# A four-layer graph kernel on one core: the turn back of the first product in 32x64 tiles, and the masks split between two passes

## The chip, the cores and the metric

The kernel runs on one core of a Trainium2 chip. The metric is the device time of one execution in microseconds; the time shown is the median of three runs.

## The reference, cut to what matters

`adj` is a sparse 5120 x 5120 float32 matrix, `x` is 5120 x 64. Four layers follow each other, each with a residual and a layer norm:

```
e  = par*par*(diag[:,None]*x @ W) + x          # users / items with their own W
h  = adj @ (adj.T @ e);  x = LN(x + LN(h)*gamma + beta + x)             # layer 0
deg = adj.sum(0)+1; z = rsqrt(deg)[:,None]*(x@W1)
x  = LN(x + relu(rsqrt(deg)[:,None]*(adj.T @ z + z) + b1))              # layer 1
x  = LN(x + 1 - 0.1*x - 0.01*sum(x*(adj@x), 1))                         # layer 2
mask = adj != 0; w = 2**-(number of later nonzeros in the row), last 100 only
x  = LN(x + w @ (x@W3) + b3)                                            # layer 3
```

## The kernel before, in words

The kernel goes through `adj` twice, in 20 panels (`NP`) of 256 columns, and then runs a third stage that reads only masks. The first pass computes layer 0 and the degrees, the second pass computes layers 1 and 2 (the panels in the order 19, 18, 0, 1, ..., 17), and the third stage computes layer 3 from one-byte masks of `adj` that the first pass has written to HBM (`mask_t`). The first pass runs from about 32 to 405 us, the second from about 460 to 832 us.

One panel, in both passes (s = 0 or 1):

- **TensorE**, `first_half` (L474, matmul L465): 40 matmuls of 128x64 weights against 256 columns of `nat`, even blocks into partitions 0 to 63 of `tacc`, odd ones into 64 to 127. This is `adj.T @ e` turned, in two partial sums. Every float32 matmul is two records in the trace, so these are 80.
- **VectorE**, `turn_quads` (L956, L960): ten transposes in 32x32 blocks of `nat` into `quad` (`at`), eight ahead of `take` and two behind it. `take` (L951, L954) copies `tacc` to `tT`.
- **ScalarE**, `clear_tacc` (L736), writes zeros to `tacc` once `tT` is there.
- **TensorE**, `second_half` of the panel *before* (L526): `quad_adds` for c = 0 to 7 (L500, 32x64 tiles of the array, 64 matmuls into four banks of `hacc`); behind c = 3 stands `back_turned` (L481, L485) for the *present* panel: two matmuls of 128x128 against `ident` turn `tT` back into `tacc`. Then `extra_adds` (L505, L513), 64 matmuls of 32x64 against 128 columns, 128 records; ahead of them TensorE waits until `tacc` has been read and cleared a second time.
- **VectorE** adds the two halves: in the first pass L984, which gives `tv`; in the second pass `x2_of` (L1067, from L1071 to L1090), a chain of 13 short steps with a stretch on ScalarE in the middle (L830, L834), whose end is `tv`.
- **ScalarE** copies `tv` into the other quadrants (`spread`, L741), and in the first pass sums the degrees (L759).
- **VectorE**, first pass only, `masks` (L964, L968): four casts `quad != 0` into a staging buffer in `hT`, the first ahead of L984, three behind it. SyncE stores each (L279), 320 KB.
- **GpSimd**, second pass only: five short steps a panel as soon as `tv` is there (L396 to L410).
- **SyncE** loads each tenth of the next panel into `nat` (L275) once TensorE and VectorE are done with it.

VectorE works in program order. It begins the transposes of panel p when `extra_adds` of the panel two before have ended (`quad_used`), since `quad` has two buffers. TensorE needs the quads and the spread `tv` of panel p only behind `first_half` of panel p + 1.

Of the kernel before, what the change touches and what calls it, by code (L numbers as in the profile page):

```python
# [23 lines left out]
P = 128  # L24
F32 = mybir.dt.float32
# [18 lines left out]
def resnorm_kernel(nc, x, adj, W_u, diag_u, par_u, W_i, diag_i, par_i, gamma, beta, W1, b1, W3, b3, out):  # L44
# [21 lines left out]
    RB = RW // P  # L66
    LATE_DEG = 2
    assert N == NB * 2 * BANK and NP % 2 == 0 and NP >= 6 and 2 * F == P and RB * Q == K

# [7 lines left out]
    with ctx:  # L77
# [53 lines left out]

        hacc = ctx.enter_context(nc.psum_tensor("hacc", [P, NB * BANK], F32))
        tacc = ctx.enter_context(nc.psum_tensor("tacc", [P, BANK], F32))
        turn = [ctx.enter_context(nc.psum_tensor(f"turn{i}", [P, BANK], F32)) for i in range(2)]

# [14 lines left out]
        back_read = [tv_ready[0], sem("back_read1")]  # L150
        mask_made = sem("mask_made")
        quad_ready = [sem(f"quad_ready{s}") for s in range(2)]
        quad_used = [sem(f"quad_used{s}") for s in range(2)]
        tacc_clear = [sem(f"tacc_clear{s}") for s in range(2)]
        trep_ready = [sem(f"trep_ready{s}") for s in range(2)]
        deg_done = sem("deg_done")
# [73 lines left out]

        extra = [bank[:, EXTRA] for bank in (bank_of(NB - 1), turn[0], turn[1], tacc)]
        EXTRA_GROUP = [0, NB - 1]
        MAIN_K = [KB, 0]
# [19 lines left out]
        def _(sp):  # L253
# [40 lines left out]
            for i, w in enumerate((W1, W3)):  # L294
                load_weight(2 + i, w, in_late)
            with sp.Fori(0, NP - 1) as p:
                for grp in range(NG):
                    load_group(0, p, grp, (p + 1) * PW, p * NG)
                for m in range(NM):
                    wait_alone(sp, mask_made, p * NM + m + 1)  # L300
                    store_mask(p, m)
            for m in range(NM):
                sp.wait_ge(mask_made, (NP - 1) * NM + m + 1)
                store_mask(NP - 1, m)


            for grp in range(NG):
                load_group(1, 0, grp, (NP - 2) * PW, None)
            with sp.Fori(1, NP - 1) as p:
                for grp in range(NG):  # L310
                    load_group(1, p, grp, (p - 1) * PW, (p - 1) * NG)

# [127 lines left out]
        def _(pe):  # L440
# [33 lines left out]
            def first_half(s, p):  # L474

                pe.wait_ge(tacc_clear[s], 2 * p)
                for grp in range(NG):
                    pe.wait_ge(nat_in[grp], 16 * (p + 1) if s == 0 else 16 * (p + NP))
                    first_group(s, p, grp, False)

            def back_turned(s, p):  # L481

                pe.wait_ge(tacc_clear[s], 2 * p + 1)
                for j in range(JP):
                    last = mm(tacc[:, j * P:(j + 1) * P], tT[:, j * P:(j + 1) * P], ident[:, :],  # L485
                              start=False, stop=True, skip_group_check=True)
                last.then_inc(back_done[s], 1)
# [221 lines left out]
        def _(act):  # L709
# [52 lines left out]
            def first_panel(p, par_, n=C):  # L762

                act.wait_ge(tT_ready[0], p + 1)
                clear_tacc(0)
                act.wait_ge(tv_ready[0], p + 1)
                clear_tacc(0)
                spread(0, p, par_)
                degrees(p, par_, n)
# [32 lines left out]
            for m in range(NM):  # L802
                act.wait_ge(mask_out[m], 16 * NP)
            extra_out(0)
# [17 lines left out]
            def second_panel(p, par_):  # L822

                act.wait_ge(tT_ready[1], p + 1)
                clear_tacc(1)
                act.wait_ge(back_read[1], p + 1)
                clear_tacc(1)
# [14 lines left out]
            with act.Fori(1, NP // 2) as h:  # L842
                second_panel(2 * h, buf(1, 0))
                second_panel(2 * h + 1, buf(1, 1))
            extra_out(1)
            main_out(1, (2, 0))
# [41 lines left out]
        def _(dve):  # L888
# [74 lines left out]

            def masks(p, par_, m):  # L964

                if not (isinstance(p, int) and p == 0):
                    wait_alone(dve, mask_out[m], p * 16)
                V.tensor_scalar(mstage[m].rearrange("p (c k a) -> p c k a", c=2, k=K), quad[par_][:, 2 * m:2 * m + 2, :, :],  # L968
                                0.0, None, ALU.not_equal, saturate=False).then_inc(mask_made, 1)

            def first_panel(p, par_):

# [6 lines left out]
                wait_alone(dve, quad_ready[0], (p + 1) * NG)  # L979
                masks(p, par_, 0)  # L980
# [3 lines left out]
                V.tensor_reduce(tv[par_][:, :, :], tacc[:, 0:PW].rearrange("p (j h f) -> p j f h", j=JP, h=2), AX_X,  # L984
                                ALU.add).then_inc(tv_ready[0], 1)
                for m in range(1, NM):
                    masks(p, par_, m)

            first_panel(0, 0)
            dve.wait_ge(consts, 12)  # L990
            V.tensor_reduce(same_b, ident[:, :].rearrange("p (q b) -> p b q", q=Q), AX_X, ALU.add).then_inc(same_b_ready, 1)
            first_panel(1, 1)
            dve.wait_ge(in_late, 16 * 8)
            V.tensor_tensor(centerg[:, :].rearrange("p (n f) -> p n f", n=2), center[:, :].rearrange("p (n f) -> p n f", n=2),
                            over_n(rows[:, 0, :], 2), ALU.mult).then_inc(centerg_ready, 1)
            with dve.Fori(1, NP // 2) as h:
                first_panel(2 * h, 0)
                first_panel(2 * h + 1, 1)
            V.tensor_reduce(degq[:, NP - 1, LATE_DEG:C], quad[1][:, LATE_DEG:C, :, :].rearrange("p c k a -> p c (k a)"),
# [67 lines left out]
            def x2_of(p, par_, column_block):  # L1067
                y, negmean, ss = cy, sm[:, 0, 0:JP], sm[:, 1, 0:JP]
                sd, r0, u = (sm[:, i, 0:JP] for i in (3, 4, 5))
                dve.wait_ge(back_done[1], p + 1)  # L1070
                V.tensor_reduce(y, tacc[:, 0:PW].rearrange("p (j h f) -> p j f h", j=JP, h=2), AX_X,  # L1071
                                ALU.add).then_inc(back_read[1], 1)
# [22 lines left out]

            def second_panel(p, par_, column_block):
# [13 lines left out]
            second_panel(0, buf(1, 0), (NP - 1) * JP)  # L1110
            second_panel(1, buf(1, 1), (NP - 2) * JP)
            before = done[0]
            with dve.Fori(1, NP // 2) as h:
                done[0] = before + (2 * h - 2) * X2_LINKS
                second_panel(2 * h, buf(1, 0), (2 * h - 2) * JP)
                second_panel(2 * h + 1, buf(1, 1), (2 * h - 1) * JP)
            done[0] = before + (NP - 2) * X2_LINKS
# [145 lines left out]
```

## Time and profile before

| | us |
|---|---|
| median of 3 runs | 1161.15 (1159.22 to 1190.36) |
| the profiled execution | 1162.62 |
| its span, first to last instruction | 1160.9 |
| busy in the span: TensorE / VectorE / ScalarE / GpSimd | 1084.3 / 931.9 / 653.8 / 71.6 |
| DMA | 261.90 MB, 226 GB/s in the mean |

Rows below are lines of the profile of that execution. A timeline row is: start in us, duration in us, engine, line, operation, tile written <- tiles read, shapes, count of merged records, and in brackets the idle time of the engine ahead of it with what ended it. The "32*64" of a matmul is its weights, the next pair its moving operand.

### The profile page before, as it was taken

The page shows a single profiled execution, that of the slowest core. Times are in us where ns is not written, and L with a number is a line of the kernel's source. Part 1 is how long each engine was busy: PE and PEld are TensorE (multiplying, and loading weights), DVE is VectorE, ACT ScalarE, POOL GpSimd, SP SyncE. Part 2 cuts the span into 40 slices and gives each one's busy share as a digit, 9 for nine tenths or more (in the row PEclk, how much of TensorE's full clock was granted, in tenths as well). Part 3 has the DMA queues.
Part 4 walks back from the last instruction along what each step waited for, and adds up shares of the span by engine and source line. Part 5 has one row for each costly group of instructions (what it writes and reads, how often), then busy time and mean ns, then how long its engine had stood idle before and what let it go on. Part 6 is the DMA issues. An engine that isn't in the chain of part 4 may idle for free.

```text
span 1160.9 us, 40324 instructions
## 1 busy us (share of the span) xinstructions
PE 1084.3 (93%) x15357; PEld 649.5 (56%) x15357; DVE 931.9 (80%) x1555; ACT 653.8 (56%) x1680; POOL 71.6 (6%) x131
## 2 busy tenths in 40 slices
PE   7599999999999977899999999999879899999995
PEld 5256555555656554455565655556446565555553
DVE  5989999999999965777877878787479677677676
ACT  1568787787878763323232332323257678788684
POOL 1400000000000000101010110100111100000000
PEclk9889999999999988999999999999989899999998
DMA  8999999999999605688989898897550395444301
GB/s 237 302 328 337 352 353 354 346 355 348 355 355 351 202 4 159 223 284 264 299 264 309 257 297 278 268 298 240 113 115 1 78 216 118 92 91 91 69 1 23
DMA packets 267024, 261.90 MB, mean 226 GB/s; under 512 B 26284, under 2 KB 266964, under 8 KB 266964
## 3 DMA queue, kind: packets, MB, share of 16 engines
q1 hardware_dynamic: 266964, 261.16, 74.1%
q8 instruction: 31, 0.51, 0.2%
q14 instruction: 29, 0.24, 0.1%
HBM read 232.28 MB, written 27.53 MB: 224 GB/s over the span
## 4 chain that ended last, share of the span: by engine, by line
PE 85%; DVE 8%; ACT 2%; issue 2%; SPq 1%; DMA 1%; DVEq 0%; POOL 0%; ACTq 0%; POOLq 0%
PE tacc L465 28%; PE hacc L500 24%; PE hacc L646 8%; PE hacc L678 6%; PE hacc L680 6%; PE turn L513 3%; PE tacc L485 2%; PE hacc L513 2%; DVE at L960 2%; PE tacc L513 2%; DVE hT L968 1%; PE tacc L678 1%; PE tacc L680 1%; PE turn L444 1%; SPq L275 1%
## 5 line engine op out<-in xcount | busy, mean ns | idle before, releaser
L960 DVE STREAM_TRANSPOSE at<-nat 128x1024 f32<-128x1024 f32 x390 | 447.8, 1209 | 27.9 <-PE tacc L513 27.9
L465 PE MATMUL tacc<-nat,ez 128*64 128x256 f32 x3200 | 365.1, 387 | 16.3 <-ACT tacc L737 9.7
L465 PEld LDWEIGHTS tacc<-nat,ez 128*64 128x64 f32 x3200 | 233.8, 139 | 138.2 <-issue 20.0
L500 PE MATMUL hacc<-at,tv 32*64 32x512 f32 x1280 | 298.3, 597 | 0.0
L500 PE MATMUL hacc<-at,xT 32*64 32x512 f32 x3840 | 297.2, 597 | 1.1 <-issue 1.1
L1216 DVE CAST wr<-at 128x512 fp32r<-128x512 bf16 (+1 forms) x480 | 174.1, 399 | 69.3 <-ACT at L865 52.2
L865 ACT ACTIVATE at<-hacc 128x512 int16<-128x512 f32 x320 | 174.3, 597 | 69.6 <-PE hacc L680 69.2
L737 ACT ACTIVATE tacc<-ident 128x256 f32<-128x256 f32 x80 | 30.7, 384 | 302.1 <-DVE tT L954 149.1
L759 ACT ACTIVATE work<-at 128x1280 bf16<-128x1280 f32 x154 | 193.3, 1256 | 0.5
L500 PEld LDWEIGHTS hacc<-at,xT 32*64 32x64 f32 x3840 | 105.0, 132 | 122.0 <-issue 121.2
L748 ACT ACTIVATE xT<-tv 32x128 f32<-32x128 f32 x480 | 147.5, 307 | 37.2 <-DVE tv L1090 31.6
L646 PE MATMUL hacc<-wr,s 128*128 128x512 f32 (+1 forms) x480 | 134.8, 389 | 3.3 <-DVE wr L1216 3.3
L968 DVE TENSOR_SCALAR hT<-at 128x2560 fp8e4<-128x2560 f32 x80 | 125.9, 1616 | 5.8 <-DVE at L960 5.6
L500 PEld LDWEIGHTS hacc<-at,tv 32*64 32x64 f32 x1280 | 94.7, 132 | 20.1 <-issue 15.2
L678 PE MATMUL hacc<-nat,rest 128*128 128x512 fp8e4 x256 | 100.0, 390 | 0.0
L680 PE MATMUL hacc<-nat,upto 128*128 128x512 fp8e4 x256 | 98.2, 386 | 0.0
L646 PEld LDWEIGHTS hacc<-wr,s 128*128 128x128 f32 x480 | 80.2, 193 | 12.9 <-DVE wr L1216 4.2
L513 PE MATMUL turn<-at,xT 32*64 32x128 f32 x1920 | 82.8, 273 | 0.0
L513 PEld LDWEIGHTS turn<-at,xT 32*64 32x64 f32 x1920 | 77.4, 131 | 2.2 <-issue 2.2
L513 PE MATMUL hacc<-at,xT 32*64 32x128 f32 x960 | 72.9, 273 | 2.3 <-issue 2.3
L513 PE MATMUL tacc<-at,xT 32*64 32x128 f32 x960 | 73.3, 274 | 0.0
L865 ACT ACTIVATE at<-tacc 128x256 int16<-128x256 f32 x160 | 63.2, 395 | 0.0
(155 smaller groups left out, 1115.2 us busy)
## 6 DMA issues: line engine op xcount, KB each, us to landing
nat<-in_adj SPq DMA_DIRECT2D x390, 512.0 KB, 6.8
mask_t<-hT SPq DMA_DIRECT2D x80, 320.0 KB, 5.9
nat<-mask_t SPq DMA_DIRECT2D x64, 320.0 KB, 6.7
at<-mask_t SPq DMA_DIRECT2D x16, 320.0 KB, 10.4
xa<-in_x SPq DMA_DIRECT2D x5, 256.0 KB, 3.9
ez<-xb SPq DMA_DIRECT2D x16, 80.0 KB, 2.2
out_x<-xa SPq DMA_DIRECT2D x16, 80.0 KB, 2.0
W<-in_L_gnn_W_u SPq DMA_DIRECT2D x2, 16.0 KB, 2.3
```

The costliest lines, as they stand in the source:

```text
L465: return mm(tacc[h * F:(h + 1) * F, 0:PW], ez[:, k, :], nat[:, k, :], start=opens, stop=(k >= K - 2), skip_group_check=True)
L500: last = mm(hacc[h * F:(h + 1) * F, q * BANK:(q + 1) * BANK], x_of_quadrant(par_, q, x, j), cols[:, h, :, :], start=(first and c == 0), st ...
L513: last = mm(extra[q][h * F:(h + 1) * F, :], x_of_quadrant(par_, q, x, j), cols, start=(first and c == 0), stop=(last_panel and c == C - 1) ...
L646: mm(acc[c], s2[:, K - 1 - n, :], weights(n, c), start=(n == 0), stop=(n == K - 1), skip_group_check=True).then_inc(w_used, 1)
L678: mm(cnt[c], rest[:, :], mask[(n - 1) // KB][:, KB - 1 - (n - 1) % KB, cols], start=False, stop=False, skip_group_check=True)
L680: mm(cnt[c], upto[:, :], mask[n // KB][:, KB - 1 - n % KB, cols], start=(n == 0), stop=False, skip_group_check=True).then_inc(cnt_done, 1)
L748: last = nc.scalar.activation(trep[par_][q * QP:(q + 1) * QP, x, :, :], tv[par_][x * QP:(x + 1) * QP, :, :], copy)
L759: nc.scalar.activation(slot, quad[par_][:, c, :, :], copy, accum_out=degq[:, bass.ds(p, 1), c]).then_inc(deg_done, 1)
L865: nc.scalar.activation(wbits[c][n % 2], cnt[c], ACT.Relu).then_inc(bits_ready, 1)
L960: V.transpose(quad[par_][:, :, GK * grp:GK * (grp + 1), :].rearrange("p c k a -> p k c a"), nat[:, GK * grp:GK * (grp + 1), :].rearrange(" ...
L968: V.tensor_scalar(mstage[m].rearrange("p (c k a) -> p c k a", c=2, k=K), quad[par_][:, 2 * m:2 * m + 2, :, :], 0.0, None, ALU.not_equal, s ...
L1216: V.tensor_copy(weights(n, c), wbits[c][n % 2].bitcast(BF16)).then_inc(w_ready, 1)
```

## The change

There are two edits.

- `back_turned` no longer uses two 128x128 matmuls into `tacc`. It uses 16 matmuls of 32x64 weights (parts of `tT`) against a 32x32 part of `ident`, one row group of 32 partitions into each of the banks 4 to 7, at columns 384 to 447. `tacc` is cleared once a panel; the new region is cleared by `clear_back` once it has been read. The waits are re-counted.
- Of the 80 masks, 50 are made and stored in the first pass (masks 0, 1, 2 of the even panels, 0, 1 of the odd ones) and 30 in the second, from the quads that it makes again (mask 3 of the even ones, masks 2 and 3 of the odd ones). In the second pass one mask stands between the transposes and `x2_of`; every other panel has a second one behind `x2_of`.

```diff
+    EARLY = [[0, 1, 2], [0, 1]]
+    LATE = [[3], [2, 3]]
...
+        ps = ctx.enter_context(nc.psum_tensor("ps", [P, 8 * BANK], F32))
+        hacc = ps[:, 0:NB * BANK]
+        turn = [ps[:, (NB + i) * BANK:(NB + 1 + i) * BANK] for i in range(2)]
+        tacc = ps[:, 7 * BANK:8 * BANK]
...
+        BACK = slice(PW + P, PW + P + F)
+        sides = ps[:, (NB - 1) * BANK:8 * BANK].rearrange("p (q n) -> p q n", q=Q)
+        back = [sides[:, q, BACK] for q in range(Q)]
+        back_halves = sides[:, :, BACK].rearrange("p (h g) (j i) -> p j g i h", h=2, j=JP)
...
             with sp.Fori(1, NP // 2 - 1) as h:
+                for odd in range(2):
+                    for grp in range(NG):
+                        load_group(1, 2 * h + odd, grp, (2 * h + odd - 1) * PW, (2 * h + odd - 1) * NG)
+                    store_masks(1, 2 * h + odd - 2, h * late + odd * len(LATE[0]), LATE[odd])
...
             def first_half(s, p):
-                pe.wait_ge(tacc_clear[s], 2 * p)
+                pe.wait_ge(tacc_clear[s], p)
...
             def back_turned(s, p):
-                pe.wait_ge(tacc_clear[s], 2 * p + 1)
+                pe.wait_ge(tacc_clear[s], p + 1)
+                fresh = isinstance(p, int) and p == 0
                 for j in range(JP):
-                    last = mm(tacc[:, j * P:(j + 1) * P], tT[:, j * P:(j + 1) * P], ident[:, :],
-                              start=False, stop=True, skip_group_check=True)
+                    for h in range(2):
+                        for q in range(Q):
+                            part = slice(q * QP, (q + 1) * QP)
+                            last = mm(back[q][h * F:(h + 1) * F, j * QP:(j + 1) * QP],
+                                      tT[part, j * P + h * F:j * P + (h + 1) * F], ident[part, part],
+                                      start=fresh, stop=True, skip_group_check=True)
...
-                pe.wait_ge(tacc_clear[s], 2 * back_of + 2)
+                pe.wait_ge(back_clear[s], back_of + 1)
                 extra_adds(s, par_, first, False).then_inc(quad_used[s], 1)
...
+            def clear_back(s):
+                nc.scalar.activation(sides[:, :, BACK],
+                                     ident[:, 0:F].rearrange("p (a i) -> p a i", a=1).broadcast_to([P, Q, F]),
+                                     copy, scale=0.0).then_inc(back_clear[s], 1)
...
             def first_panel(p, par_, half):
-                for m in range(1, NM):
-                    masks(p, par_, m)
+                for m in EARLY[par_][1:]:
+                    masks(0, par_, m, stored_early(p, half, par_, m))
...
             def second_panel(p, par_, column_block, half):
                 if turns:
                     turn_quads(1, p, par_, range(TAKE, NG))
+                    wait_alone(dve, quad_ready[1], p * NG)
+                masks(1, par_, LATE[odd][0], stored_late(p, half, odd, LATE[odd][0]))
                 x2_of(p, par_, column_block)
+                for m in LATE[odd][1:]:
+                    masks(1, par_, m, stored_late(p, half, odd, m))
```

## Rows read from the trace of the kernel before

**Rows 1.** The profile page, chain that ended last: share of the span by engine.
```profile
PE 85%; DVE 8%; ACT 2%; issue 2%; SPq 1%; DMA 1%; DVEq 0%; POOL 0%; ACTq 0%; POOLq 0%
```

**Rows 2.** Windows, both passes: length, PE, PEld, DVE, ACT, POOL, clock, DMA, GB/s.
```profile
85.00:395.00 310.00, 308.92 (x5680) 183.85 (x5664) 295.11 (x267) 243.64 (x505) 0.00 (x0) 1.00 1.05 345
510.00:800.00 290.00, 288.68 (x5226) 169.23 (x5230) 230.27 (x356) 85.43 (x293) 28.20 (x76) 1.00 0.88 281
```

**Rows 3.** The chain in order of time, one panel of the first pass.
```profile
237.54 8.78 PE tacc L465 x80
...
249.94 0.64 PE tacc L485 x4
...
256.18 5.83 PE tacc L465 x52
```

**Rows 4.** Timeline of TensorE around the turn back and the extra adds.
```profile
230.79 0.60 PE L500 MATMUL hacc<-at,xT 32*64 32x512 f32 x3
...
232.00 0.64 PE L500 MATMUL hacc<-at,tv 32*64 32x512 f32 x1
...
232.48 0.59 PE L500 MATMUL hacc<-at,tv 32*64 32x512 f32 x1
...
235.06 0.60 PE L500 MATMUL hacc<-at,xT 32*64 32x512 f32 x3
...
235.48 0.27 PE L513 MATMUL hacc<-at,tv 32*64 32x128 f32 x1
...
235.53 0.27 PE L513 MATMUL tacc<-at,xT 32*64 32x128 f32 x1
...
237.27 0.27 PE L513 MATMUL tacc<-at,tv 32*64 32x128 f32 x1
```

**Rows 5.** Timeline of VectorE, the same panel of the first pass.
```profile
237.76 9.13 DVE L960 STREAM_TRANSPOSE at<-nat 128x1024 f32<-128x1024 f32 x8 [0.63 <-PE tacc L513]
...
249.73 1.49 DVE L968 TENSOR_SCALAR hT<-at 128x2560 fp8e4<-128x2560 f32 x1 [0.26 <-DVE at L960]
251.14 0.42 DVE L984 TENSOR_REDUCE tv<-tacc 128x128 f32<-128x256 f32 x1
251.48 4.29 DVE L968 TENSOR_SCALAR hT<-at 128x2560 fp8e4<-128x2560 f32 x3
256.28 1.25 DVE L960 STREAM_TRANSPOSE at<-nat 128x1024 f32<-128x1024 f32 x1 [0.51 <-PE tacc L513]
```

**Rows 6.** Timeline of VectorE, second pass: panels 3, 10, 11 and 19 begin.
```profile
508.92 3.50 DVE L960 STREAM_TRANSPOSE at<-nat 128x1024 f32<-128x1024 f32 x3 [0.71 <-PE tacc L513]
...
639.64 9.13 DVE L960 STREAM_TRANSPOSE at<-nat 128x1024 f32<-128x1024 f32 x8 [0.66 <-PE tacc L513]
...
649.00 2.36 DVE L960 STREAM_TRANSPOSE at<-nat 128x1024 f32<-128x1024 f32 x2
652.78 0.42 DVE L1071 TENSOR_REDUCE work<-tacc 128x128 f32<-128x256 f32 x1 [1.43 <-PE tacc L485]
...
657.17 0.54 DVE L1090 TENSOR_SCALAR tv<-work,sm 128x64 f32<-128x64 f32 x2 [0.20 <-DVE sm L1085]
658.42 1.25 DVE L960 STREAM_TRANSPOSE at<-nat 128x1024 f32<-128x1024 f32 x1 [0.71 <-PE tacc L513]
...
807.31 9.13 DVE L960 STREAM_TRANSPOSE at<-nat 128x1024 f32<-128x1024 f32 x8 [0.71 <-PE tacc L513]
```

**Rows 7.** Timeline of VectorE and GpSimd, first panel of the first pass.
```profile
31.77 6.69 DVE L968 TENSOR_SCALAR hT<-at 128x2560 fp8e4<-128x2560 f32 x1
38.71 9.40 DVE L968 TENSOR_SCALAR hT<-at 128x2560 fp8e4<-128x2560 f32 x3
```
```profile
30.45 6.67 POOL L380 TENSOR_SCALAR xb<-xa 128x2560 f32<-128x2560 f32 x1 [26.21 <-DMA W<-in_L_gnn_weight]
```

**Rows 8.** Timeline of GpSimd, second pass: the first of five steps of a panel.
```profile
657.77 0.29 POOL L407 COPY xa<-tv 128x128 f32<-128x128 f32 x1 [16.64 <-DVE tv L1090]
```

**Rows 9.** Windows: the first product of panel 2, behind an idle stretch of TensorE.
```profile
68.20:78.74 10.54, 10.54 (x95) 6.49 (x90) 9.13 (x8) 8.34 (x14) 0.00 (x0) 0.84 0.84 276
```

More of the change, by code:

```diff
@@ L130, in resnorm_kernel @@
         sm = sb("sm", [P, 7, K])
-        hacc = ctx.enter_context(nc.psum_tensor("hacc", [P, NB * BANK], F32))
-        tacc = ctx.enter_context(nc.psum_tensor("tacc", [P, BANK], F32))
-        turn = [ctx.enter_context(nc.psum_tensor(f"turn{i}", [P, BANK], F32)) for i in range(2)]
+        ps = ctx.enter_context(nc.psum_tensor("ps", [P, 8 * BANK], F32))
+        hacc = ps[:, 0:NB * BANK]
+        turn = [ps[:, (NB + i) * BANK:(NB + 1 + i) * BANK] for i in range(2)]
+        tacc = ps[:, 7 * BANK:8 * BANK]
         in_factors = sem("in_factors")
@@ L150, in resnorm_kernel @@
         back_read = [tv_ready[0], sem("back_read1")]
-        mask_made = sem("mask_made")
+        mask_made = [sem(f"mask_made{s}") for s in range(2)]
         quad_ready = [sem(f"quad_ready{s}") for s in range(2)]
@@ L154, in resnorm_kernel @@
         tacc_clear = [sem(f"tacc_clear{s}") for s in range(2)]
+        back_clear = [sem(f"back_clear{s}") for s in range(2)]
         trep_ready = [sem(f"trep_ready{s}") for s in range(2)]
@@ L295, in _, with store_masks @@
                 load_weight(2 + i, w, in_late)
[L296 to L304, printed above, removed]
+            def store_masks(s, panel, made, which):
+                for i, m in enumerate(which):
+                    wait_alone(sp, mask_made[s], made + i + 1)
+                    store_mask(panel, m)
+            early, late = len(EARLY[0] + EARLY[1]), len(LATE[0] + LATE[1])
+            with sp.Fori(0, NP // 2 - 1) as h:
+                for odd in range(2):
+                    for grp in range(NG):
+                        load_group(0, 2 * h + odd, grp, (2 * h + odd + 1) * PW, (2 * h + odd) * NG)
+                    store_masks(0, 2 * h + odd, h * early + odd * len(EARLY[0]), EARLY[odd])
+            for grp in range(NG):
+                load_group(0, NP - 2, grp, (NP - 1) * PW, (NP - 2) * NG)
+            store_masks(0, NP - 2, (NP // 2 - 1) * early, EARLY[0])
+            store_masks(0, NP - 1, (NP // 2 - 1) * early + len(EARLY[0]), EARLY[1])
             for grp in range(NG):
                 load_group(1, 0, grp, (NP - 2) * PW, None)
-            with sp.Fori(1, NP - 1) as p:
-                for grp in range(NG):
-                    load_group(1, p, grp, (p - 1) * PW, (p - 1) * NG)
+            store_masks(1, NP - 1, 0, LATE[1])
+            for grp in range(NG):
+                load_group(1, 1, grp, 0, 0)
+            store_masks(1, NP - 2, len(LATE[1]), LATE[0])
+            with sp.Fori(1, NP // 2 - 1) as h:
+                for odd in range(2):
+                    for grp in range(NG):
+                        load_group(1, 2 * h + odd, grp, (2 * h + odd - 1) * PW, (2 * h + odd - 1) * NG)
+                    store_masks(1, 2 * h + odd - 2, h * late + odd * len(LATE[0]), LATE[odd])
+            for grp in range(NG):
+                load_group(1, NP - 2, grp, (NP - 3) * PW, (NP - 3) * NG)
+            store_masks(1, NP - 4, (NP // 2 - 1) * late, LATE[0])
+            store_masks(1, NP - 3, (NP // 2 - 1) * late + len(LATE[0]), LATE[1])
             def load_mask(r, q):
@@ L474, in first_half @@
             def first_half(s, p):
-                pe.wait_ge(tacc_clear[s], 2 * p)
+                pe.wait_ge(tacc_clear[s], p)
+                if isinstance(p, int):
+                    pe.wait_ge(back_clear[s], p)
                 for grp in range(NG):
@@ L766, in first_panel @@
                 act.wait_ge(tv_ready[0], p + 1)
-                clear_tacc(0)
+                clear_back(0)
                 spread(0, p, par_)
@@ L802, in _ @@
             for m in range(NM):
-                act.wait_ge(mask_out[m], 16 * NP)
+                if any(m in e for e in EARLY):
+                    act.wait_ge(mask_out[m], 16 * sum(NP // 2 for e in EARLY if m in e))
             extra_out(0)
@@ L826, in second_panel @@
                 act.wait_ge(back_read[1], p + 1)
-                clear_tacc(1)
+                clear_back(1)
                 act.wait_ge(mean_ready, p + 1)
@@ L844, in _ @@
                 second_panel(2 * h + 1, buf(1, 1))
+            for m in range(NM):
+                act.wait_ge(mask_out[m], 16 * NP)
             extra_out(1)
@@ L962, in turn_quads, with masks, stored_early, stored_late @@
                                 ).then_inc(quad_ready[s], 1)
-            def masks(p, par_, m):
-                if not (isinstance(p, int) and p == 0):
-                    wait_alone(dve, mask_out[m], p * 16)
+            def masks(s, par_, m, stored):
+                if not (isinstance(stored, int) and stored == 0):
+                    wait_alone(dve, mask_out[m], stored * 16)
                 V.tensor_scalar(mstage[m].rearrange("p (c k a) -> p c k a", c=2, k=K), quad[par_][:, 2 * m:2 * m + 2, :, :],
-                                0.0, None, ALU.not_equal, saturate=False).then_inc(mask_made, 1)
-            def first_panel(p, par_):
+                                0.0, None, ALU.not_equal, saturate=False).then_inc(mask_made[s], 1)
+            def stored_early(p, half, odd, m):
+                return p if all(m in e for e in EARLY) else half
+            def stored_late(p, half, odd, m):
+                return half + NP // 2 if any(m in e for e in EARLY) else p
+            def first_panel(p, par_, half):
                 if not (isinstance(p, int) and p < 2):
@@ L979, in first_panel @@
                 wait_alone(dve, quad_ready[0], (p + 1) * NG)
-                masks(p, par_, 0)
+                masks(0, par_, 0, p)
                 dve.wait_ge(back_done[0], p + 1)
@@ L983, in first_panel @@
                     dve.wait_ge(trep_ready[0], p - 1)
-                V.tensor_reduce(tv[par_][:, :, :], tacc[:, 0:PW].rearrange("p (j h f) -> p j f h", j=JP, h=2), AX_X,
+                V.tensor_reduce(tv[par_][:, :, :].rearrange("p j (g i) -> p j g i", g=2), back_halves, AX_X,
                                 ALU.add).then_inc(tv_ready[0], 1)
-                for m in range(1, NM):
-                    masks(p, par_, m)
-            first_panel(0, 0)
+                for m in EARLY[par_][1:]:
+                    masks(0, par_, m, stored_early(p, half, par_, m))
+            first_panel(0, 0, 0)
             dve.wait_ge(consts, 12)
             V.tensor_reduce(same_b, ident[:, :].rearrange("p (q b) -> p b q", q=Q), AX_X, ALU.add).then_inc(same_b_ready, 1)
-            first_panel(1, 1)
+            first_panel(1, 1, 0)
             dve.wait_ge(in_late, 16 * 8)
@@ L996, in _ @@
             with dve.Fori(1, NP // 2) as h:
-                first_panel(2 * h, 0)
-                first_panel(2 * h + 1, 1)
+                first_panel(2 * h, 0, h)
+                first_panel(2 * h + 1, 1, h)
             V.tensor_reduce(degq[:, NP - 1, LATE_DEG:C], quad[1][:, LATE_DEG:C, :, :].rearrange("p c k a -> p c (k a)"),
@@ L1070, in x2_of @@
                 dve.wait_ge(back_done[1], p + 1)
-                V.tensor_reduce(y, tacc[:, 0:PW].rearrange("p (j h f) -> p j f h", j=JP, h=2), AX_X,
+                V.tensor_reduce(y.rearrange("p j (g i) -> p j g i", g=2), back_halves, AX_X,
                                 ALU.add).then_inc(back_read[1], 1)
@@ L1094, in _, with second_panel @@
             X2_LINKS = 4 + 4
-            def second_panel(p, par_, column_block):
+            def second_panel(p, par_, column_block, half):
+                odd = par_ if isinstance(p, int) and p < 2 else 1 - par_
                 if isinstance(p, int) and p == 1:
@@ L1107, in second_panel @@
                     turn_quads(1, p, par_, range(TAKE, NG))
+                    wait_alone(dve, quad_ready[1], p * NG)
+                masks(1, par_, LATE[odd][0], stored_late(p, half, odd, LATE[odd][0]))
                 x2_of(p, par_, column_block)
-            second_panel(0, buf(1, 0), (NP - 1) * JP)
-            second_panel(1, buf(1, 1), (NP - 2) * JP)
+                for m in LATE[odd][1:]:
+                    masks(1, par_, m, stored_late(p, half, odd, m))
+            second_panel(0, buf(1, 0), (NP - 1) * JP, 0)
+            second_panel(1, buf(1, 1), (NP - 2) * JP, 1)
             before = done[0]
@@ L1114, in _ @@
                 done[0] = before + (2 * h - 2) * X2_LINKS
-                second_panel(2 * h, buf(1, 0), (2 * h - 2) * JP)
-                second_panel(2 * h + 1, buf(1, 1), (2 * h - 1) * JP)
+                second_panel(2 * h, buf(1, 0), (2 * h - 2) * JP, h)
+                second_panel(2 * h + 1, buf(1, 1), (2 * h - 1) * JP, h)
             done[0] = before + (NP - 2) * X2_LINKS
```

## The prediction

> **What bounds the kernel now.** I read the chain of waits first: 85% of it lies on TensorE [rows 1]. The windows over the steady part of each pass then show how near the others are. In the first pass TensorE is busy 308.9 of 310 us, VectorE 295.1, ScalarE 243.6, and the DMA engines move 345 GB/s; in the second TensorE 288.7 of 290, VectorE 230.3, DMA 281 GB/s [rows 2]. The chain in order of time gives a panel: from one first product to the next are 256.18 - 237.54 = 18.64 us, and within it the turn back stands with 0.64 [rows 3]. In the second pass, from the transposes of panel 3 to those of panel 19, 16 panels take 807.31 - 508.92 = 298.39 us, 18.65 each [rows 6]. So both passes go at TensorE's pace, 18.6 us a panel.
>
> What a busy share hides is that VectorE works in order and that part of its second-pass idle time lies inside a chain. So I add up its own cycle for each pass, as if it never waited for TensorE:
>
> - First pass [rows 5]: from 237.76 to the end of the last mask, 251.48 + 4.29 = 255.77, are 18.01 us; then it waits 0.51 for TensorE. It has hardly 0.4 to spare.
> - Second pass [rows 6]: the ten transposes with the copy take 649.00 + 2.36 - 639.64 = 11.72. Then it waits 1.43 for the turn back. From there to the end of `tv` are 657.71 - 652.78 = 4.93, with ScalarE's stretch inside, and then 0.71 of idle time. Of that some 0.2 would stay without TensorE, as the row of L1090 has 0.20 behind a wait on VectorE's own work. Its cycle is 11.72 + 4.93 + 0.2 = 16.85, 1.75 under TensorE's 18.6.
>
> **The turn back.** TensorE's last round of L500 starts at 230.79, and the next at 232.00 [rows 4]. Rounds are 0.43 apart (512 columns), so 1.21 - 0.43 = 0.78 is the turn, and the round behind it takes 0.48 instead of 0.43: 0.83 us a panel, of which 0.64 is the matmuls and the rest the two changes of array shape. Without a change of shape nothing is lost: the last round of L500 at 235.06 is followed by L513 at 235.48, 0.42 later, although their columns differ [rows 4].
>
> The new turn is 16 matmuls, 32 records, of 32 columns in eight tiles. The trace has no such row; the nearest is L513, 128 columns in the same tiles. From below: each tile gets 4 records, and a round of eight records of L513 lasts (237.27 - 235.48)/16 = 0.11, so with a quarter of the columns 4 x 0.11/4 = 0.11 us. From above: 32 records at L513's full pace, 1.79/127 = 14 ns each, 0.45 us. The first eight records of L513 start within 0.05 us, 7 ns each, which gives 0.22 for 32; some of the weight loads will not be hidden, so I take 0.28, nearer to that burst. The turn saves 0.83 - 0.28 = 0.55 us a panel (0.38 to 0.72). The Trainium skill ("TensorEngine Tiling (Array Packing)", Key Properties) says that a change of tiling mode drains the engine, and the 0.83 agrees. The same page (Instruction Overhead) says that a matmul of one column lasts as long as one of 60. By that page a record would cost an estimated 25 ns at 2.4 GHz, 0.8 us for 32 if it held across the tiles, as the third rival below has it.
>
> The copy `clear_back` replaces the second `clear_tacc` with the same 256 elements; reading the halves from four banks is again 256 elements. I put both at nothing: ScalarE has 66 us idle in 310 [rows 2], and TensorE needs the cleared region only behind 3.6 us of L500. If that cover went, it would be 0.4 a panel at most.
>
> **The first pass.** The turn lies on TensorE, so it counts fully if the others can follow at 18.05. VectorE loses one mask in even and two in odd panels; three masks take 4.29 [rows 5], 1.43 each, so its own cycle falls from 18.01 to 16.6 and 15.2. With all four masks it would stop TensorE at about 18.1. The mask stores are 320 KB each; per panel 1.5 fewer are 0.49 MB of 6.5, so DMA falls from 345 GB/s to 345 x (6.06/6.55) x (18.6/18.05) = 329. ScalarE works 243.6/310 x 18.6 = 14.6 a panel. So 18 panels (2 to 19) x 0.55 = 9.9. At the start VectorE is the path: panel 0 makes four masks in a row ahead of panel 1's transposes [rows 7], and one of them goes, 1.43. Panel 1's turn is on the path as well, 0.6. Sum: 11.9 us gained.
>
> **The second pass.** 30 masks come in, one ahead of `x2_of` in each panel, one more behind it in every other. Behind the waiting mask stand the chain of `x2_of`, and behind that ScalarE's spread and the next transposes. Ahead of `x2_of` a mask costs 249.73 to 251.14 plus the wait for the last transpose, 0.26: 1.67 [rows 5]. The even cycle is 11.72 + 1.67 + 4.93 + 0.2 = 18.5. The odd one has 1.43 more, and 0.1 for GpSimd, which starts its first step (0.29 us) as `tv` ends [rows 6, 8]: 20.05. The pair is 38.55, 19.3 a panel: above TensorE's new 18.05 and above the old 18.65. VectorE becomes the bound. The gap from transposes to `x2_of` no longer hides the mask, because only 1.4 + 0.5 us were free and on average 2.4 are wanted.
>
> TensorE then waits ahead of the extra adds and of the turn, 1.2 us a panel, and its own 0.55 is hidden. From panel 3 to 19: 8 x 38.55 - 298.39 = +10.0. Ahead of panel 3: mask 3 of panel 19 pushes the first transposes back by 1.5; panel 1's turn and the still TensorE-paced panel 2 return 0.55 each; with 0.2 for mask 2 +0.6. The last `x2_of` comes later by +0.4. Sum: 11.0 us lost. The stores lie in SyncE's queue behind the loads of their panel; their mask is ready before the next transposes are, so no load waits for them, and DMA goes to 281 + 0.49 MB in 19.3 us, some 300 GB/s, under the first pass's 345. The last mask is made some 1.6 us behind the last chain, and TensorE still has a whole panel of L500 and L513 to do then, 2 x 3.62 + 1.8 = 9 us [rows 3, 4]; that covers its store, and I put it at nothing.
>
> **The sum.** 1162.62 - 11.9 + 11.0 = 1161.7 for the profiled execution, 0.9 less. Applied to the median of 1161.15, which is 1.5 below the profiled run: 1160.3 us. Two real effects of 1% cancel.
>
> **The rivals.**
>
> 1. The second pass stays at TensorE's pace. For it: VectorE's busy time is only 230.3/290 x 18.6 = 14.8 a panel, and 1.5 masks make 17.0, under 18.05. Against it: 2.0 us of the 4.93 are waits inside the chain that no mask can fill, as the order is fixed. It would give 11.9 + 17 x 0.55 - 1 = 20.2 off: 1141.
> 2. The slower side: the second mask of the odd panels against GpSimd. In panel 0 a mask that takes 1.49 elsewhere lasted 6.69, while a GpSimd step ran from 30.45 to 37.12; it ended 1.34 behind it, and three masks that should take 4.3 took 9.40 [rows 7]. So a mask waits for GpSimd. In the second pass it comes just as GpSimd starts five steps, some 2 us. If it gets in only behind all five, each odd panel is 1.7 longer: 8 x 1.7 = +13.6, 1174. Against it: between the steps there are gaps, and in the chain above I let it wait for one. The Trainium skill ("SBUF — State Buffer", Who interferes with whom) calls this an exclusive lock that is held for a whole instruction. By that a mask waits for one step, and the rows of panel 0 agree.
> 3. The small matmuls are no cheaper than the old turn: 0.83/32 = 26 ns a record. Then the first pass keeps only 2.0, the second is still VectorE's: 1160.3 + 9.9 = 1170. Against it is the 7 ns burst and the 14 ns pace.
> 4. TensorE's waits lower its clock. Behind an idle stretch the first product took 10.54 at a granted clock of 0.84 instead of 8.78, part of it at 1.2 GHz [rows 3, 9]. The waits here are about 1.3 us at a time, and 1.7 more would be mostly hidden behind VectorE. With 1 us left in 17 panels: 1177.
>
> **How the numbers follow.** Forecast 0.58, within 1153 to 1168 (the turn's bounds are 3 us each way, VectorE's cycle 0.25 a panel either way 4). Rival 1: 0.18. Rival 2: 0.11. Rival 3: 0.08. Rival 4: 0.05. The range from rival 1 to rival 2, 1141 to 1176, leaves some 2 in 10 out. A measurement can tell about 2% from no change, here 1138 and 1184. Faster than that needs rival 1 and the turn at its lower bound of 0.11 (1135): 0.06. Slower needs two of the others together: 0.05. Within 2%: 0.89.
>
> **What would show it.** In the changed profile: TensorE's rounds on both sides of the turn 0.7 apart instead of 1.21; first-pass panels of 18.05; in the second pass VectorE starts its transposes 18.5 and 20.05 us apart with no wait for TensorE ahead of L1071 or L960, and TensorE shows waits for ScalarE's clearing ahead of the extra adds. The forecast is wrong if second-pass panels stay at 18.1 (rival 1), if the second mask lasts 3 us (rival 2), if first-pass panels stay at 18.6 (rival 3), or if the granted clock of the second pass falls below 1.0 (rival 4).

## The result, and the profile after

The changed kernel takes 1164.76 us (median of 9 runs), against 1161.15 before. The ratio is 1.0039, 95% interval 1.0026 to 1.0052: slower by 3 to 6 us, where 0.9 us less was forecast. It lies inside the range, but on the other side of no change. One of the nine executions before, the 1190.36, fell in a slower state and is left out of the ratio. The profiled execution took 1163.42 us, with a span of 1161.7.

Line numbers moved: the first product is L490, the quad adds L532, the turn L516, the extra adds L545, the transposes L1000, the masks L1008, the chain of `x2_of` L1119 to L1138; all PSUM tiles are now called `ps`. The windows of the steady part of each pass (busy us of PE, PEld, DVE, ACT, POOL, then clock, DMA share, GB/s), to be read beside [rows 2], whose windows are somewhat longer:

```profile
85.00:375.00 290.00, 287.15 (x5793) 180.56 (x5793) 248.14 (x231) 227.62 (x469) 0.00 (x0) 1.00 1.01 329
...
560.00:800.00 240.00, 231.85 (x4541) 141.86 (x4544) 209.84 (x303) 69.12 (x237) 31.53 (x64) 1.00 0.91 296
```

In the first pass VectorE has fallen to 86% and DMA to 329 GB/s. In the second TensorE has fallen from 99.5% to 96.6% and VectorE has risen from 79% to 87%. That VectorE is the bound of the second pass with 13% idle is seen in its timeline, two panels of that pass:

```profile
599.20 9.12 DVE L1000 STREAM_TRANSPOSE at<-nat 128x1024 f32<-128x1024 f32 x8
...
611.25 1.49 DVE L1008 TENSOR_SCALAR hT<-at 128x2560 fp8e4<-128x2560 f32 x1 [0.35 <-DVE at L1000]
612.66 0.42 DVE L1119 TENSOR_REDUCE work<-ps 128x128 f32<-128x256 f32 x1
...
616.09 0.17 DVE L1130 RECIPROCAL sm<-sm 128x2 f32<-128x2 f32 x1 [1.17 <-ACT sm L872]
...
617.71 9.13 DVE L1000 STREAM_TRANSPOSE at<-nat 128x1024 f32<-128x1024 f32 x8
...
636.32 1.49 DVE L1008 TENSOR_SCALAR hT<-at 128x2560 fp8e4<-128x2560 f32 x1 [0.25 <-DVE tv L1138]
637.73 2.36 DVE L1000 STREAM_TRANSPOSE at<-nat 128x1024 f32<-128x1024 f32 x2
```

The even cycle is 617.71 - 599.20 = 18.51, the odd one 637.73 - 617.71 = 20.02, 38.53 a pair. Nowhere does a bracket name TensorE, as L1071 and L960 had in [rows 6]. The list of waits, from 560 to 800 us, shows the other side: TensorE's weight loads now wait for the two clearings by ScalarE, which follow VectorE's steps (total us, times, longest).

```profile
PEld ps L545 <- ACT ps L774: 13.6, 12, 1.3
PEld ps L516 <- ACT ps L769: 12.0, 12, 1.8
```

The turn, in TensorE's timeline, beside [rows 4]:

```profile
227.03 0.60 PE L532 MATMUL ps<-at,xT 32*64 32x512 f32 x3
...
227.46 0.53 PE L516 MATMUL ps<-ident,tT 32*64 32x32 f32 x28
227.77 0.64 PE L532 MATMUL ps<-at,tv 32*64 32x512 f32 x1
...
228.25 0.59 PE L532 MATMUL ps<-at,tv 32*64 32x512 f32 x1
```

The turn begins one plain round, 0.43, behind the last one, without a gap. From 227.03 to 227.77 are 0.74, and the round behind it takes 0.48: (0.74 - 0.43) + 0.05 = 0.36 us for the turn, instead of 0.83.

And rows that the sum did not have, from the chain in order of time of the changed kernel:

```profile
82.96 1.86 issue
...
103.44 1.82 issue
...
496.61 2.12 issue
...
519.00 2.47 issue
```

Each stands in the middle of TensorE's extra adds, where no instruction waits for a semaphore ("issue" is time in which the engine waited for nothing that the profile shows). The same list of the kernel before has two such rows in the passes:

```profile
65.81 1.99 issue
...
484.96 3.16 issue
```

VectorE copies `tacc` (`take`) once a panel, so these copies mark the panels. Those of panels 3 and 4 of the first pass:

```profile
95.24 0.38 DVE L994 COPY tT<-ps 128x256 f32<-128x256 f32 x1
...
115.51 0.38 DVE L994 COPY tT<-ps 128x256 f32<-128x256 f32 x1
```

They are 20.27 us apart, where the later ones are 18.14 apart in the mean. Where the time went, from these copies in both profiles:

| stretch | before | after | difference | forecast |
|---|---|---|---|---|
| start to panel 1 | 57.4 | 56.1 | -1.3 | -1.4 |
| panel 1 to 19, first pass | 338.3 | 331.6 | -6.7 | -10.5 |
| between the passes | 67.0 | 65.8 | -1.2 | 0 |
| panel 0 to 3, second pass | 55.3 | 56.5 | +1.2 | +0.6 |
| panel 3 to 19, second pass | 298.4 | 309.5 | +11.1 | +10.0 |
| to the end of the last chain | 8.7 | 9.4 | +0.7 | +0.4 |

The differences add up to 3.8, near the 3.7 by which the end of the last `tv` moved (825.1 to 828.8 us). That agrees with the ratio. In these two executions the third stage, which is not changed, happened to be 2.9 us shorter; executions of one kernel scatter by that much.

### The profile page after: what moved, and what is told of

Read it like the earlier page. It is cut to its first block, busy times and chain, and to the rows that moved or that the text cites. A ratio compares the mean times of both kernels' runs of the same rounds, so it can differ in the third digit from the quotient of the medians.

```text
span 1161.7 us, 42311 instructions
## 1 busy us (share of the span) xinstructions
PE 1065.3 (92%) x16477; PEld 662.3 (57%) x16477; DVE 931.7 (80%) x1555; ACT 653.4 (56%) x1680; POOL 84.9 (7%) x131
## 4 chain that ended last, share of the span: by engine, by line
PE 56%; DVE 30%; issue 6%; ACT 4%; SPq 1%; DMA 1%; DVEq 1%; POOL 0%; ACTq 0%; POOLq 0%
DVE at L1000 18%; PE ps L490 15%; PE ps L532 14%; PE ps L678 8%; PE ps L710 7%; PE ps L712 7%; PE ps L545 4%; DVE hT L1008 4%; ACT work L868 1%; PE ps L469 1%; ACT work L755 1%; SPq L283 1%; DMA nat<-in_adj 1%; DVE tv L1138 1%; PE ps L483 1%
## 5 line engine op out<-in xcount | busy, mean ns | idle before, releaser
L1000 DVE STREAM_TRANSPOSE at<-nat 128x1024 f32<-128x1024 f32 x390 | 447.6, 1209 | 48.8 <-PE ps L545 47.7
L490 PE MATMUL ps<-nat,ez 128*64 128x256 f32 x3200 | 361.7, 384 | 16.8 <-issue 9.3
L490 PEld LDWEIGHTS ps<-nat,ez 128*64 128x64 f32 x3200 | 231.3, 138 | 133.9 <-issue 21.8
L532 PE MATMUL ps<-at,tv 32*64 32x512 f32 x1280 | 301.5, 599 | 0.0
L532 PE MATMUL ps<-at,xT 32*64 32x512 f32 x3840 | 299.2, 599 | 0.0
L905 ACT ACTIVATE at<-ps 128x512 int16<-128x512 f32 (+1 forms) x480 | 218.3, 529 | 68.1 <-PE ps L712 67.8
L532 PEld LDWEIGHTS ps<-at,xT 32*64 32x64 f32 x3840 | 125.4, 133 | 102.5 <-issue 97.4
L1008 DVE TENSOR_SCALAR hT<-at 128x2560 fp8e4<-128x2560 f32 x80 | 127.4, 1603 | 14.6 <-DVE at L1000 12.2
L678 PE MATMUL ps<-wr,s 128*128 128x512 f32 (+1 forms) x480 | 133.1, 385 | 3.6 <-DVE wr L1269 3.6
L710 PE MATMUL ps<-nat,rest 128*128 128x512 fp8e4 (+1 forms) x384 | 134.1, 349 | 0.0
L712 PE MATMUL ps<-nat,upto 128*128 128x512 fp8e4 (+1 forms) x384 | 125.2, 347 | 0.0
L532 PEld LDWEIGHTS ps<-at,tv 32*64 32x64 f32 x1280 | 105.9, 133 | 15.2 <-issue 13.6
L545 PEld LDWEIGHTS ps<-at,tv 32*64 32x64 f32 x1280 | 78.9, 132 | 33.6 <-ACT ps L774 17.1
L545 PE MATMUL ps<-at,tv 32*64 32x128 f32 x1280 | 86.0, 275 | 11.2 <-ACT xT L785 6.3
L545 PE MATMUL ps<-at,xT 32*64 32x128 f32 x3840 | 85.1, 275 | 8.3 <-issue 8.3
L545 PEld LDWEIGHTS ps<-at,xT 32*64 32x64 f32 x3840 | 79.3, 132 | 9.2 <-issue 9.2
```

The lines of the kernel that those rows point to most:

```text
L490: return mm(tacc[h * F:(h + 1) * F, 0:PW], ez[:, k, :], nat[:, k, :], start=opens, stop=(k >= K - 2), skip_group_check=True)
L532: last = mm(hacc[h * F:(h + 1) * F, q * BANK:(q + 1) * BANK], x_of_quadrant(par_, q, x, j), cols[:, h, :, :], start=(first and c == 0), st ...
L545: last = mm(extra[q][h * F:(h + 1) * F, :], x_of_quadrant(par_, q, x, j), cols, start=(first and c == 0), stop=(last_panel and c == C - 1) ...
L678: mm(acc[c], s2[:, K - 1 - n, :], weights(n, c), start=(n == 0), stop=(n == K - 1), skip_group_check=True).then_inc(w_used, 1)
L710: mm(cnt[c], rest[:, :], mask[(n - 1) // KB][:, KB - 1 - (n - 1) % KB, cols], start=False, stop=False, skip_group_check=True)
L712: mm(cnt[c], upto[:, :], mask[n // KB][:, KB - 1 - n % KB, cols], start=(n == 0), stop=False, skip_group_check=True).then_inc(cnt_done, 1)
```

## The experiments

**Theory A**: VectorE's own cycle paces the second pass, and the masks alone cause the loss there. **Rival B**: the new turn, or its clearing, slows the second pass. **Rival C**: DMA limits the first pass. Later, a second question: what are the stalls.

**1. The new turn alone** (`e1_turn_only`).

```diff
-    EARLY = [[0, 1, 2], [0, 1]]
-    LATE = [[3], [2, 3]]
+    EARLY = [[0, 1, 2, 3], [0, 1, 2, 3]]
+    LATE = [[], []]
...
-                masks(1, par_, LATE[odd][0], stored_late(p, half, odd, LATE[odd][0]))
```

> The new turn alone; all four masks in the first pass, none in the second, as before the change. Theory A (VectorE's own cycle, 38.5 us a pair, is what paces the second pass of the changed kernel): the second pass goes back to TensorE's pace, now 18.15 us a panel, with no waits for the clearing; the first pass stays near 18.15, as VectorE's own 18.0 just fits. Some 1147 us, 0.988 of before. Rival B (the new turn itself, with its clearing of four banks, slows the second pass): second-pass panels stay at 19.3, about 1163. Rival C (DMA: 6.55 MB a panel is as much as it can move at 352 GB/s): the second pass as in A, but first-pass panels at 18.6, about 1155.

Measured: 1146.73 us, ratio 0.9875 (0.9833 to 0.9917), faster than both kernels. Its windows from 125 to 375 and from 560 to 800 us:

```profile
125.00:375.00 250.00, 249.09 (x5051) 156.88 (x5042) 244.33 (x221) 199.91 (x411) 0.00 (x0) 1.00 1.09 360
560.00:800.00 240.00, 239.00 (x4824) 150.88 (x4822) 194.31 (x303) 73.36 (x252) 23.34 (x63) 1.00 0.88 284
```

TensorE is back at 99.6% in the second pass, and its panels last 18.16 us. B falls. So does C: with all masks in it the first pass also goes at 18.14 a panel, and DMA moves 360 GB/s there, more than the 345 of the kernel before [rows 2]. VectorE is busy 97.7% and still fits. The masks had not needed to move for this turn.

**2. The masks alone** (`e2_masks_only`), with the turn, the waits and the clearing of before in both passes (`OLD = (0, 1)`; the edits of the waits, the clearing and the reading of the halves are left out here):

```diff
+                if s in OLD:
+                    pe.wait_ge(tacc_clear[s], 2 * p + 1)
+                    for j in range(JP):
+                        last = mm(tacc[:, j * P:(j + 1) * P], tT[:, j * P:(j + 1) * P], ident[:, :],
+                                  start=False, stop=True, skip_group_check=True)
+                    last.then_inc(back_done[s], 1)
+                    return
...
```

> The masks 5:3 with the old turn in both passes. Theory A: the first pass gains nothing (18.6 us a panel, VectorE idle 2 to 3.5 us in it), only 1 to 1.5 us at its start; the second is paced by VectorE at 18.5 and 20.0 us in turn, 19.27 a panel, 10 us more over 16 panels. Some 1170 us, 1.008 of before. Rival B: second-pass panels at 18.6, 1160. If the extra stalls of TensorE without a releaser (1.8 to 2.5 us each) belong to the longer code of the new turn, there are two of them again in the passes, not five.

Measured: 1173.15 us, ratio 1.0084 (1.0053 to 1.0115). First-pass panels last 18.61, second-pass ones 18.52 and 20.02 in turn, to a hundredth as in the changed kernel, although the turn is the old one. A stands. Two starts of a panel in its second pass, 18.52 apart, with the second mask ahead of the first of them:

```profile
609.38 1.49 DVE L1021 TENSOR_SCALAR hT<-at 128x2560 fp8e4<-128x2560 f32 x1 [0.25 <-DVE tv L1153]
610.79 9.12 DVE L1013 STREAM_TRANSPOSE at<-nat 128x1024 f32<-128x1024 f32 x8
...
629.31 9.13 DVE L1013 STREAM_TRANSPOSE at<-nat 128x1024 f32<-128x1024 f32 x8
```

TensorE's stalls without a releaser: two in the passes, 2.17 us in the first and 2.91 in the second.

**3. The mask in ScalarE's gap** (`e3_mask_in_gap`).

```diff
-            def x2_of(p, par_, column_block):
+            def x2_of(p, par_, column_block, fill):
...
+                fill()
                 dve.wait_ge(x2_sd_ready, p + 1)
...
-                masks(1, par_, LATE[odd][0], stored_late(p, half, odd, LATE[odd][0]))
-                x2_of(p, par_, column_block)
-                for m in LATE[odd][1:]:
+                for m in LATE[odd][:-1]:
                     masks(1, par_, m, stored_late(p, half, odd, m))
+                m = LATE[odd][-1]
+                x2_of(p, par_, column_block, lambda: masks(1, par_, m, stored_late(p, half, odd, m)))
```

> The changed kernel, 5:3, but in the second pass the last mask of each panel stands inside x2_of, where VectorE waits 1.17 us for ScalarE; the other mask of the odd panels stands ahead of x2_of. Theory A: VectorE's own cycles are 11.72 + 4.93 + 0.2 + (1.43 - 1.17) = 17.1 (even) and 18.8 (odd), 35.9 a pair, under TensorE's 36.3, so the second pass goes at 18.15: 16 panels x 1.1 = 18 us less than the changed kernel, some 1147 us. Rival B (turn or stores are what slows the second pass): no change from 1165. Rival D (a mask in the gap delays the chain by its whole 1.43): cycles 18.3 and 20.0, no gain.

Measured: 1152.93 us, ratio 0.9906 (0.9874 to 0.9939): 12 us less than the changed kernel, for the same work in another order. Its even panels:

```profile
611.44 1.50 DVE L1008 TENSOR_SCALAR hT<-at 128x2560 fp8e4<-128x2560 f32 x1
612.84 0.16 DVE L1131 RECIPROCAL sm<-sm 128x2 f32<-128x2 f32 x1
```

The mask fills the wait for ScalarE, and the reciprocal follows without idle time. B and D fall. The cycles are 17.2 and 19.4, 36.6 a pair, just above TensorE's 36.3. 17.1 and 18.8 had been expected, and 1147 us, which was missed by 6; the odd one has 0.6 more, as the turn-round of VectorE's loop, until then under the second mask, lies open:

```profile
633.86 9.13 DVE L1000 STREAM_TRANSPOSE at<-nat 128x1024 f32<-128x1024 f32 x8 [0.64 <-DVE tv L1139]
```

**4. The same, six masks early and two late in a pair** (`e4_gap_6to2`): `EARLY = [[0, 1, 2], [0, 1, 2]]`, `LATE = [[3], [3]]`, in the code of experiment 3.

> As the kernel with the mask in the gap, but three masks of every panel in the first pass and one in the second, always inside x2_of's wait for ScalarE. Theory A: VectorE's own cycle is 16.6 in the first pass and 17.1 in the second, both under TensorE's 18.15; 1147 us, the same as with 5:3 in the gap. Rival C (DMA limits the first pass): 6.22 MB in 18.15 us are 343 GB/s, under 352, so still no loss. Rival B: about 1165.

Measured: 1150.28 us, ratio 0.9881 (0.9849 to 0.9914). The second-pass pair is 36.28 us, TensorE's pace, as expected. The level of 1147 was missed by 3; panels 3 and 4 of its first pass and the first panels of its second lose time, and its chain shows stalls of 1.80, 1.75, 1.27, 1.84 and 2.47 us there.

**5. The old turn in the first pass only** (`e5_old_turn_first_pass`): `OLD = (0,)` in the code of experiment 2.

> 5:3 masks, the old turn in the first pass, the new one in the second only. Theory A (VectorE paces the second pass, so the new turn is worth nothing there): the second pass as with the old turn, 18.5 and 20.0 us in turn; the first at 18.6; so as the kernel with the masks alone, 1173 us, within 3. Rival E (the new turn is worth its 0.47 us a panel in the second pass too): 1165. On the stalls of TensorE in the extra adds: one in the first pass (old code), three in the second (longer code), if they belong to the code of each loop.

Measured: 1169.84 us, ratio 1.0078 (1.0051 to 1.0105), beside 1.0084 with the old turn in both; the intervals overlap. In the second pass the new turn is worth nothing measurable, and its panels are 18.52 and 20.02. Stalls: one in the first pass (1.25), two of TensorE's in the second (1.78, 2.57), where three had been expected.

**6. Every matmul of the turn twice** (`e6_turn_twice`). The sum that the turn adds to comes out doubled.

```diff
-                for j in range(JP):
+                for j in [j for j in range(JP) for again in range(2)]:
```

> The changed kernel with each of the 16 matmuls of the new turn done twice (the sum they add to is doubled). It measures what 32 more such records cost on TensorE: the first pass, which TensorE paces at 18.14 us a panel, becomes 18.14 plus their cost. If the new turn's 0.36 is all its own stream: 18.50. If part of it is a fixed cost of changing shape within the tiles: 18.25 to 18.4. The second pass, paced by VectorE, stays at 38.53 us a pair. If the stalls belong to the length of the loop's code, there are at least as many as in the changed kernel (two in the first pass, three in the second), and not at an earlier panel only.

Measured, one execution: 1224.42 us, 60 more than the changed kernel, which had not been expected. The first pass gives what was asked: 18.46 us a panel instead of 18.14, so 32 more records cost 0.32, and nearly all of the turn's 0.36 is its own stream, 10 ns a record. Three stalls of 2 to 3 us stand in the first panels of this pass. The second pass did not stay at 38.53: pairs took 42 to 45 us. Its chain in order of time, and its window from 560 to 800 us:

```profile
574.46 1.78 PE ps L545 x124
576.25 5.11 issue
581.36 10.88 PE ps L490 x80
```

```profile
560.00:800.00 240.00, 216.21 (x4371) 138.28 (x4367) 184.10 (x269) 60.13 (x208) 25.81 (x52) 0.94 0.82 264
```

A stall of 5.11 us, then a first product of 10.88 instead of 8.8. The granted clock of the stretch is 0.94 in the mean, so part of it ran at 1.2 GHz. And this goes on to the end of the pass, with stalls of up to 5.8 us; every second panel takes 23 to 26 us. The DMA view of the same stretch, 560 to 800 us, has a queue for instructions, first in this kernel, then in the changed one:

```profile
q8 instruction: 27, 0.44, 0.9%
```

```profile
q8 instruction: 1, 0.02, 0.0%
```

27 packets of 16 KB of instructions in 240 us, where the changed kernel fetches one. They do not come evenly. From 576 to 624 us, about one turn of TensorE's loop of two panels, there are nine, and from 665 to 712 again nine; from 624 to 665 and from 712 to 753 there is none:

```profile
q8 instruction: 9, 0.15, 1.5%
```

```profile
q8 instruction: 9, 0.15, 1.3%
```

So instructions are fetched again every second time round, and the long stalls (5.11 at 576, 5.04 at 665, 5.44 at 753 us) stand where a burst begins. From 125 to 370 us, in the first pass, no packet comes.

**7. A shorter loop with the new turn in it** (`e7_short_extra`): `for c in range(C - 2)` in `extra_adds`. It leaves out a quarter of the extra adds, so one group of rows of the sums is incomplete in each pass.

> The changed kernel with the extra adds of the last two of eight parts left out in both passes (the fifth group of the output is incomplete): 32 records fewer, so that each loop's code on TensorE is a little shorter than before the change, with the new turn in it. If the stalls belong to the length of the code: one in each pass, as before the change, and first-pass panels 3 and 4 last as long as the later ones, about 17.7 us. If they belong to the new turn itself or to the changed order of DMA: panels 3 and 4 are again some 2 us longer than the later ones. The second pass stays at 38.53 us a pair (Theory A).

Measured, one execution: 1147.14 us. The second pass is 38.54 a pair, as A says. First-pass panels are 17.70; panels 3 and 4 take 18.73 and 18.45, so 1.8 is lost in both together (they had been expected to last as long as the later ones), where the changed kernel has 20.26 and 20.27, 4.2 lost. One stall of TensorE with more than 0.9 us is left in each pass, as expected: the row below, and one off the chain at 502.1 us with 1.03.

```profile
82.72 0.95 issue
```

Together, with the records (weight loads and matmuls) in one turn of TensorE's loop, two panels, counted from the groups of one panel, and the stalls on the chain (for experiment 7 also the one beside it):

| kernel | records in the loop | stalls over 0.9 us, first pass; second pass |
|---|---|---|
| 7, short | 1344 | 0.95; 1.03 |
| before | 1360 | 1.99; 3.16 |
| 2, old turn | 1360 | 2.17; 2.91 |
| 5, old turn in the first pass | 1360, then 1472 | 1.25; 1.78, 2.57 |
| changed | 1472 | 1.86, 1.82; 1.06, 2.12, 2.47 |
| 1, masks all early | 1472 | 1.86, 1.83; 1.66, 1.84, 2.67 |
| 6, turn twice | 1600 | three of 2 to 3; nine of 1.4 to 5.8, spread over the whole pass |

The new turn has 32 records where the old one had 4; with their weight loads that is 112 more in the loop. The number of stalls follows the turn, and so the number of instructions, and not the masks: experiments 1 and 3 to 5 have the loop of the changed kernel wherever they have the new turn. (Experiment 5 has two stalls in its second pass, the others with the new turn three.) That the stalls are instruction fetches is shown for experiment 6 by its packets. For the others it rests on the time: each of the five stalls of the changed kernel has one packet of 16 KB within 1 to 2 us of its start. But the number of packets does not follow the stalls, 8 from 60 to 125 us in the changed kernel and 7 in the kernel before and in experiment 7, and the view does not name the engine that they are for. The Trainium skill ("Runtime: NRT & Kernel Launch", Instruction fetch mechanics) says that TensorE's instruction memory holds 2048 instructions, that it is refilled in blocks of 256, 16 KiB, and that a taken branch whose target lies outside the current window of two blocks forces a fetch. The packets of 16 KB agree. The window does not: by it a branch back over 1472 records would fetch every time round, and the changed kernel fetches one packet in 240 us of the second pass and none from 125 to 370 us, so here the measurement decides. Why 1600 records are fetched again in the second pass, and not in the first, where the loop is as long, and why only every second time round, stays open; how the loops lie against the blocks was not tried.

## Why the prediction was wrong, point by point

- *Both passes go at TensorE's pace; VectorE's own cycle is 18.01 and 16.85*: right. Experiment 1 shows the first at 18.14 with all four masks.
- *The turn costs 0.83 and will cost 0.28*: mechanism right, this term mis-sized. It costs 0.36, and a panel of the first pass fell from 18.61 to 18.14 instead of 18.05. Experiment 6 gives 10 ns a record, between the 7 ns of the burst, to which I had gone too near, and the 14 ns of L513. Over 18 panels: 1.4 us. Third rival (26 ns): out.
- *18 panels x 0.55 and 0.6 for panel 1 in the first pass*: this is the step that failed. The sum took every panel at the steady pace. Panels 3 and 4 took 20.26 and 20.27, each with a stall of 1.8 us; with 0.7 in panel 2 they lost 5.0 us against the steady pace. The kernel before lost 3.2 in its panels 2 and 3, so 1.8 us of the gain went there. That this comes with the new turn and not with the masks is seen in experiment 1 (20.27 and 20.27, the same two stalls) and in experiments 2 and 5 (old turn, one stall). With the turn's size (1.4) that is 3.2 of the 3.9 that the first pass fell short, 8.0 us instead of 11.9. Most of the rest is a turn counted once too often: the 18 panels and panel 1 make 19 turns, but the turn of panel 19 stands behind the last copy, and from that copy to ScalarE's copy of the sums (L789, now L826) both kernels take 20.4 us, so it gained nothing there.
- *The second pass is paced by VectorE at 18.5 and 20.05, 38.55 a pair*: right, 38.53. Experiments 1, 2 and 5 show that the masks alone do it. From panel 3 to 19 the loss was 11.1 instead of 10.0, since panel 4 began 1.2 late behind one more stall; another 0.6 was lost ahead of panel 3, and 0.3 at the end: 13.0 lost instead of 11.0.
- *GpSimd against the second mask*: rival 2 is out, and the 0.1 that the sum had for it was close. What happened is the reverse: in odd panels GpSimd's second step waits for the mask, 1.47 us instead of 0.30. The Trainium skill ("SBUF — State Buffer", Who interferes with whom) says that, where a VectorE instruction also uses the ports that it shares with GpSimd, whoever issues first gets them for the whole instruction; [rows 7] show the one direction and the rows below the other, with the mask running from 636.32 for 1.49 us. GpSimd has 16 us to spare, so it costs nothing.

```profile
618.00 0.30 POOL L433 TENSOR_SCALAR xb<-tv 128x128 f32<-128x128 f32 x1
...
636.50 1.47 POOL L433 TENSOR_SCALAR xb<-tv 128x128 f32<-128x128 f32 x1
```

- *Rival 1, the second pass stays at TensorE's pace*: wrong for this order and number of masks. It holds in experiment 4, with the mask in the gap and one mask a panel in the second pass.
- *Rival 4, the clock*: in the steady second pass of the changed kernel the granted clock stays 1.00. Of the kernels here only experiment 6, with stalls of 5 us, has less from 560 to 800 us, 0.94.
- *Nothing between the passes*: 1.2 us less there, not expected and not explained.
- *The range from rival 1 to rival 2, 1141 to 1176*: rival 2's own sum is 1174.

So two real effects did cancel in the main, but as 8.0 us gained and 13.0 lost where 11.9 and 11.0 were forecast; with the 1.2 between the passes that makes the 3.8 of the table. Which side the rest fell on was decided by terms of 0.6 to 2 us: the turn's size, the turn counted once too often, and the stalls in both passes. That the time still lies in the range is owed to the small size of these terms, and not to having had them.

The fastest complete version here is experiment 1: the new turn, the masks left where they were, 1146.73 us. Experiment 4, with 1150.28, cannot be told from it.

## What to carry to other kernels

Add up each engine's own cycle along its program order, waits inside chains included, before moving work to it: an engine with 21% idle had room for 1.75 us a panel and was given 2.4 in the mean. Idle time can be used only where it stands; a step of 1.4 us put into a wait of 1.2 cost 0.3 us, and put ahead of the chain 1.7. Replacing few large instructions by many small ones has a second price beside their stream, the length of the loop: look for it in the "issue" rows of the first turns of a loop and in the instruction queue of the DMA view.

## What the runs showed of the hardware that had not been expected

A loop of TensorE with 1472 records runs nearly without a fetch after its first turns (one packet in 240 us). With 1600 records, instructions were fetched again every second time round to the end of one of two passes, with stalls of up to 5.8 us; the whole kernel took 60 us more, of which some 6 are the 32 more records in 18 panels of the first pass. DMA moved 360 GB/s over 250 us in experiment 1, where the kernel before had 352 over the same stretch and I had thought of that as a limit.
